# Band 0's steps between the tap steps of the second offset round, and the clamp of four bands on GpSimd

**Trace summary.** The page is one execution under the profiler, slowest core; times in us unless marked ns, Lnnn a source line. Parts: engine busy times, 40 slices in busy tenths (PEclk is TensorE's granted clock), DMA queues, the critical chain, the costliest instruction groups (busy, mean ns, idle before and its releaser), DMA issues.

```text
span 549.5 us, 7188 instructions; the slowest of 8 cores (545.1 to 549.5 us)
## 1 busy us (share of the span) xinstructions
PE 478.4 (87%) x2324; PEld 289.8 (53%) x2324; DVE 325.3 (59%) x750; ACT 355.3 (65%) x833; POOL 114.7 (21%) x137
## 2 busy tenths in 40 slices
PE   0399989999767998789999989999998999999980
PEld 0343335455433454566666666654676666776660
DVE  3502376888985567777665886552556555556314
ACT  1255543334213234899998997675899999999723
POOL 1000004575512156442220322010100121000000
PEclk9999999999966999799999999999999999999996
DMA  8767625222000121111101110421111111221303
GB/s 185 206 152 163 155 54 119 55 66 75 13 0 3 37 77 43 50 44 39 46 26 46 45 45 27 133 64 34 50 53 48 45 46 46 55 58 42 146 0 123
DMA packets 17204, 37.27 MB, mean 68 GB/s; under 512 B 5889, under 2 KB 7957, under 8 KB 17032
## 3 DMA queue, kind: packets, MB, share of 16 engines
q1 hardware_dynamic: 17160, 36.74, 25.1%
HBM read 17.66 MB, written 6.65 MB: 44 GB/s over the span
## 4 chain that ended last, share of the span: by engine, by line
PE 46%; ACT 18%; issue 16%; DVE 10%; SPq 5%; DMA 2%; POOL 1%; ACTq 0%; POOLq 0%; DVEq 0%
PE pair L1759 8%; PE pair L1770 7%; ACT pair L1111 6%; PE pair L1742 6%; SPq L809 5%; PE pair L1803 5%; PE pair L1676 4%; PE pair L1713 4%; PE pair L1714 3%; ACT S L1115 3%; ACT sampled L1089 3%; PE pair L1786 2%; DVE xp L1355 1%; DVE S L1485 1%; ACT S L1121 1%
## 5 line engine op out<-in xcount | busy, mean ns | idle before, releaser
L1111 ACT ACTIVATE pair<-pair 121x560 f32<-121x560 f32 (+1 forms) x180 | 125.9, 700 | 21.1 <-PE pair L1803 20.6
L1485 DVE SCALAR_TENSOR_TENSOR S<-pair,S 121x280 f32<-121x280 f32 (+1 forms) x180 | 86.8, 482 | 88.6 <-ACT S L1115 76.1
L1759 PE MATMUL pair<-S,gT 121*128 121x225 f32 (+3 forms) x416 | 133.4, 405 | 2.2 <-DVE S L1495 0.9
L1770 PE MATMUL pair<-sampled,def_w 128*128 128x280 f32 (+2 forms) x378 | 123.6, 415 | 0.7 <-ACT sampled L1089 0.7
L1089 ACT ACTIVATE sampled<-pair 128x225 f32<-128x225 f32 (+2 forms) x208 | 85.6, 414 | 14.2 <-PE pair L1759 13.5
L1355 DVE SCALAR_TENSOR_TENSOR xp<-pair,gw,vp 128x448 f32<-128x448 f32 x119 | 78.0, 679 | 25.3 <-PE pair L1714 24.8
L1115 ACT ACTIVATE S<-pair 121x280 f32<-121x280 f32 (+1 forms) x180 | 80.5, 447 | 0.1
L1759 PEld LDWEIGHTS pair<-S,gT 121*128 121x128 f32 x416 | 68.6, 192 | 18.6 <-ACT sampled L1089 6.6
L1770 PEld LDWEIGHTS pair<-sampled,def_w 128*128 128x128 f32 x378 | 68.8, 189 | 16.4 <-ACT sampled L1089 5.0
L929 POOL TENSOR_TENSOR y_im<-y_im,xp 128x448 f32<-128x448 f32 x40 | 42.7, 1068 | 63.5 <-DVE xp L1361 58.8
L1803 PE MATMUL pair<-R,sel 101*121 101x280 bf16 (+1 forms) x180 | 42.5, 318 | 10.8 <-DVE S L1485 9.7
(11 more groups left out here) (165 smaller groups left out, 566.5 us busy)
## 6 DMA issues: line engine op xcount, KB each, us to landing
gT<-pixels SPq DMA_DIRECT2D x220, 55.0 KB
stage<-xp SPq DMA_DIRECT2D x48, 130.2 KB, 2.5
stage<-xp SPq DMA_DIRECT2D x72, 72.2 KB, 2.1
x<-in_x SPq DMA_DIRECT2D x2, 896.0 KB, 7.6
pixels<-sampled SPq DMA_DIRECT2D x10, 168.0 KB
out<-d_im SPq DMA_DIRECT2D x1, 1568.0 KB, 5.5
x<-in_x SPq DMA_DIRECT2D x2, 672.0 KB, 9.2
out<-vp SPq DMA_DIRECT2D x3, 448.0 KB, 3.5
```

The costliest lines, as they stand in the source:

```text
L1111: nc.scalar.activation(both, both, ACT.Abs).then_inc(ax_ready.sem, 1)
L1485: nc.vector.scalar_tensor_tensor(to, bank[2 * (q % 2) + 1][0:SRC, 0:columns(q // TAPS)], -1.0, to, ALU.add, ALU.mult).then_inc(p_ready.sem, 1)
L1759: mm(bank[BANKS["sample", i, k][0][0]][:, 0:nt * SIZE[b] * SIZE[j]], gT_of[i % 2][:, j, :], s_of(i)[:, t0:t0 + nt, :, START[j]:START[j] + ...
L1770: last = mm(bank[BANKS["conv", i, p][0][0]][:, 0:n], def_w[:, t, :], samples_of(i)[:, t, at:at + n], start=t == 0, stop=t == TAPS - 1)
```

**Starting point.**

| what | value |
|---|---|
| time, median of 3 runs | 551.46 us (550.14 to 570.87) |
| the profiled execution's own time | 551.3 us |
| its span, slowest core (core 4) | 549.5 us (cores 545.1 to 549.5) |
| TensorE busy | 478.4 us, 87% |
| ScalarE busy | 355.3 us, 65% |
| VectorE busy | 325.3 us, 59% |
| GpSimd busy | 114.7 us, 21% |
| clamp on ScalarE, L1121: band 0 to band 3 | 36 instructions |

**Task.**

```python
# block 0: involution-like local mixing, its weights from x and k
y = (patches * wexp).sum(axis=2)              # 9 taps, a weight for each pixel
out = y * a0 + k * a1;   x = x + out
# block 1
offset = conv3x3(gn(x), offset_w) + offset_b  # 18 channels: dy, dx for each of 9 taps
py = base_y + off[:, :, 0];  px = base_x + off[:, :, 1]
samp = sum over 4 corners of x[y, x] * (1 - |py - y|) * (1 - |px - x|)
out = einsum('bkhwc,ock->bohw', samp, weight);  x = x + relu(gn(out))
```

**Modification.**

- `work_order()`: one more chunk of image 1's tap products (chunk 3) stands beside the offset taps, in every step from the fourth on (before: in every second step). Chunk 3 no longer stands beside band 0.
- From the fourth tap step of round 1 on (`FIRST_STEP = 12` of 18), band 0's nine steps stand between the offset taps, one or two in each. The transposes of the pixels start three steps earlier.
- The reach of the offsets is taken at steps (0, 4) and (1, 1) (before (0, 1) and (0, 3)), and `d_mean` and `d_scale` of image 0 stand a few steps later.
- The move of the offsets of chunk 1, which band 0 reads, is issued first.
- The clamp of the first four bands moves from ScalarE (`relu(-p)`) to GpSimd (`max(-p, 0)`, `tensor_scalar` with two operations), one step behind the product as before.

```diff
+FIRST_STEP = 12
-ACT_CUTS = CHUNKS - EARLY
+POOL_CUTS = CHUNKS - EARLY
...
-    for c in range(EARLY):
+    for c in range(EARLY + 1):
         early += tap(1, c, *range(TAPS))
         early += [("y_relu", 1, c - 1)] if c else []
...
-    for i in range(len(OFF_ROUNDS)):
-        at(0, 1 + 2 * i, ("off_reach", 0, i))
-    for c in range(EARLY, CHUNKS):
+    at(0, 4, ("off_reach", 0, 0))
+    at(1, 1, ("off_reach", 0, 1))
+    for c in range(EARLY + 1, CHUNKS):
...
-    at(TILES + 2, 4, ("d_mean", 0))
-    at(TILES + 2, 5, ("d_scale", 0))
+    at(TILES + 2, 6, ("d_mean", 0))
+    at(TILES + 2, 8, ("d_scale", 0))
...
+    steps = len(OFF_ROUNDS) * TAPS
+    for u in range(steps):
+        i, t = divmod(u, TAPS)
+        out += [("off", 0, i, t)]
+        if u < PIX_GROUPS:
+            out += [("pixels", 0, u)]
+        if u < BESIDE_OFF:
+            out += [("rows", 1, u), ("weights", 1, u), ("w_low", 1, u)]
+        else:
+            beside_off = steps - BESIDE_OFF
+            v = u - BESIDE_OFF
+            out += early[v * len(early) // beside_off:(v + 1) * len(early) // beside_off]
+        if u >= FIRST_STEP:
+            for k in range((u - FIRST_STEP) * TAPS // (steps - FIRST_STEP), (u - FIRST_STEP + 1) * TAPS // (steps - FIRST_STEP)):
+                out += step(0, k)
+        if t == TAPS - 1:
+            out += [("off_split", 0, i)]
+    out += step(0, TAPS)
+    for g in range(1, BANDS + 1):
...
-            move_offsets(0, 0, parts_of[0], R_of[0])
+            move_offsets(0, 0, parts_of[0], R_of[0], (1,))
+            move_offsets(0, 0, parts_of[0], R_of[0], (0, 2, 3))
...
+            def cut(q):
+
+                pool.wait_ge(p_ready.sem, q + 1)
+                pool.tensor_scalar(s_tap(q), s_tap(q), -1.0, 0.0, ALU.mult, ALU.max).then_inc(s_ready.sem, 1)
...
+                elif stage_name == "step" and at[0] < POOL_CUTS and at[1]:
+                    cut(at[0] * TAPS + at[1] - 1)
...
-            def cut(q):
-
-                act.wait_ge(p_ready.sem, q + 1)
-                nc.scalar.activation(s_tap(q), s_tap(q), ACT.Relu, scale=-1.0).then_inc(s_ready.sem, 1)
-
...
-                if g < ACT_CUTS and t:
-                    cut(q - 1)
```

More of the change, by code:

```diff
@@ L337, in work_order, with step @@
     at(TILES + 2, 2, ("d_moments", 0))
-    at(TILES + 2, 4, ("d_mean", 0))
-    at(TILES + 2, 5, ("d_scale", 0))
+    at(TILES + 2, 6, ("d_mean", 0))
+    at(TILES + 2, 8, ("d_scale", 0))
     for i in range(FINISH):
         at(TILES + 3 + i // 3, 1 + 3 * (i % 3), ("finish", 0, i))
-    for g in range(BANDS + 1):
+    def step(g, t):
+        return [("step", g, t), *beside.get((g, t), [])]
+    steps = len(OFF_ROUNDS) * TAPS
[17 more added lines that the diff above has]
+    for g in range(1, BANDS + 1):
         for t in range(TAPS + 1):
-            out += [("step", g, t), *beside.get((g, t), [])]
+            out += step(g, t)
     out += [("d_moments", 1), ("d_mean", 1), ("d_scale", 1), *[("finish", 1, i) for i in range(FINISH)]]
@@ L1089, in read_sample @@
                 nc.scalar.activation(samples_of(i)[:, t0:t0 + nt, at:at + n], src, ACT.Copy,
-                                     scale=1.0 if i < ACT_CUTS else -1.0).then_inc(slot_read.sem, 1)
+                                     scale=1.0 if i < POOL_CUTS else -1.0).then_inc(slot_read.sem, 1)
             def read_conv(i, p):
@@ L1490, in cut @@
                 to = s_tap(q)
-                if q == ACT_CUTS * TAPS:
+                if q == POOL_CUTS * TAPS:
                     dve.wait_ge(s_ready.sem, q)
@@ L1515, in step @@
                     product(q)
-                if ACT_CUTS <= g < BANDS and t:
+                if POOL_CUTS <= g < BANDS and t:
                     cut(q - 1)
```

**Estimate beforehand.** It took TensorE to bound the offset taps, band 0's steps to run almost alone, and ScalarE to limit band 2, with TensorE close behind. Gains of 4 + 2.5 - 0.5 = 6 us gave 545.5 us, between 539 and 552.

**Effect.** The kernel now needs 4.7% more time.

The changed kernel takes 576.66 us (median, 576.46 to 577.17) against 550.98 us for the kernel before in the same session: a ratio of 1.047, with a 95% interval of 1.045 to 1.049. It is 25.7 us slower. The profiled execution has a span of 575.0 us on its slowest core, core 6.

What follows compares the result with a forecast made beforehand.

Steps and rivals of the forecast that it cites:

- ScalarE would be relieved by about 4.6 us of a band: First four bands: clamps of 509 ns each leave ScalarE, which was the limit in band 2; some 4.6 us a band.
- the 2.5 us counted for all nine: Bands 1 and 2: gain from relieving ScalarE, out of 3.0 us of TensorE idle time, before TensorE becomes the limit.
- A clamp on GpSimd would take 0.4 to 1.0 us: First four bands: length of one clamp on GpSimd, estimated from its 558 ns cast of 448 columns.
- Nine clamps and six adds would fit a band of 14 to 16 us, "barely": GpSimd in the first four bands: clamps plus six adds of 1.07 us make 10 to 15 us a band.
- A last clamp behind an add would cost 0.5 us in all: Band ends: TensorE's samples wait for a last clamp queued behind an add on GpSimd; 0.5 us taken off the gain.
- The new order would win 4 of 9 us of idle time and low clock: Offset taps and band 0: wins 4 us of 5.5 us TensorE idle time plus at most 3.5 us of low clock.
- The other side: First four bands: GpSimd becomes the limit, samples start 2 to 3 us late, 554 us; slower by over 2% had 0.03.

**Why the prediction was wrong.**

It forecast 545.5 us, between 539 and 552; the kernel took 576.7, against 551.0 before. The main cause is the clamps on GpSimd: with them alone, in the old order, the kernel took 576.9 us. A band is 5 or 8 rows of image 0, with one clamp for each of its nine taps. TensorE cannot sample a band before its last clamp is done, and this clamp stands in GpSimd's queue between the adds of image 1. At the four points where TensorE asks for it, the heads, it stood still for 6.58, 6.26, 7.88 and 1.88 us, 22.6 us in all.

- **ScalarE would be relieved by about 4.6 us of a band, nine clamps of 509 ns.** The direction was right, the size was not. Over the whole span ScalarE's busy time fell from 355.3 to 345.5 us for 36 clamps, 9.8 us or 2.4 us a band, because its instructions overlap and one clamp filled only 0.27 us that nothing else filled. The relief was worth nothing while TensorE waited elsewhere. With four of nine clamps on GpSimd, and two adds in each band moved behind the last of them, the kernel took 549.7 us against 551.2. That is a gain of 1.5 us, beside the 2.5 us counted for all nine.
- **A clamp on GpSimd would take 0.4 to 1.0 us, from 558 ns for a cast of 448 columns.** This step failed first. It took 1.16 us for 280 columns and 1.71 for 448. A cast is no measure of a `tensor_scalar` there: with one operation in place of two it still took 0.92 and 1.32 us. The Trainium skill (GPSIMD Engine Reference, section 4.1 Engine selection) says that on GpSimd a one-input operation is roughly line-rate. The traces do not agree for this one: VectorE's clamp of 280 columns, of one operation, has a mean of 358 ns, GpSimd's with one operation 918 ns, 2.6 times as long.
- **Nine clamps and six adds would fit a band of 14 to 16 us, "barely".** This is the step that matters, and it failed twice. With the measured lengths the sum is 9 x 1.16 + 6 x 1.07 = 16.9 us, and 21.8 for the band of 448 columns, already too much. And a sum that fits is not enough: with only four clamps on GpSimd it is 11.0 us, and the kernel still took 559.5 us. The adds come late, because the first one takes a sum that VectorE forms behind the fourth product of nine. Before the change GpSimd already idled 6.39 us ahead of a band's first add, and 1.85 us behind it, and then ran five adds in a piece of 5.88 us that ended past the band's head. The later clamps went into that full half. With the clamp shortened to one operation, GpSimd's clamps became 9.9 us shorter in all and the kernel only 3.6 us.
- **A last clamp behind an add would cost 0.5 us in all.** It cost several times that. With four clamps a band on GpSimd, merely moving two adds behind the last clamp gained 9.8 us. With all nine there and the adds cut to 2 columns, 20.8 of the 26.5 us lost were gone (this run leaves out most of the sum of image 1). With the ninth clamp alone back on ScalarE, 9.2 us went. I put this down to the four clamps (5.2 us) and the four adds ahead of them (4.3 us), an estimate that the single heads do not bear out: they gained 0, 1.7 and 3.1 us.
- **The new order would win 4 of 9 us of idle time and low clock.** The order alone, with the clamps on ScalarE, took 556.9 us against 550.3, a loss of 6.6 us. TensorE's idle time in band 0 was its round trips over ScalarE and VectorE, and it did not go away with the steps' new place. With band 0's steps behind the offset taps but the rest of the new order kept, the time was the same, 556.8 us. So the loss lies in the rest, and most likely in one more chunk (8 rows) of image 1's tap products. They filled the gaps of band 0 before, and they were put where TensorE was full (19.50 of 19.50 us): the offset taps ended 5.7 us later, and band 0, without the products, was only 0.2 us shorter, with TensorE 9.01 of 16.50 us busy at a granted clock of 0.63. These products, the pixel transposes and the source loads were not run one by one, so their shares stay open. Where the steps were clumped as well, band 0's samples began 0.7 us earlier (233.15 against 233.83), and band 1's then waited 1.52 us for source loads. In the changed kernel the order's loss is hidden: bands 1 and 2 begin sampling at 257.8 and 284.3 us with the new order, and at 257.3 and 284.1 without it.
- **The other side, clamps over 1 us each, was named with 554 us.** The mechanism is the one that happened. It was priced at 2 to 3 us a head, where three heads waited 6.3 to 7.9 us, and it had too small a chance. One link of it did not show: late adds did not hold VectorE. VectorE waited for TensorE's products (9.6 us at the longest), which stood behind the stalled samples.

Contention between GpSimd and VectorE has only a small part in it. VectorE's product with the hat took 481 ns after and 482 before, its tap product 678 and 679; both read one tensor from TensorE's output. VectorE's sum of two products, which reads two tensors from SBUF, took 652 ns over the whole trace after and 626 before (32 of them, so 0.9 us in all). Three of the ten beside the four bands took 0.74 to 0.82 us in place of 0.62, all three while a clamp ran on GpSimd. The Trainium skill (GPSIMD Engine Reference, section 8 Key points) says that the two share their SBUF interfaces, with contention where a VectorE instruction is in a 2-port mode or has two SBUF inputs. These three agree with it, though with the shorter clamp of one operation two such sums kept their 0.62 us beside a clamp.

**What to carry to other kernels.**

Before work moves to an engine that is "21% busy", look at that engine's timeline within one period of the loop, not at its share: ask when its present work can start, when it ends, and what will stand ahead of the result that somebody waits for. In a queue that runs in order, put what is waited for ahead of what is not: here moving two adds of each band behind the last clamp was worth 9.8 us, where the shift of four clamps from ScalarE, with this done, was worth 1.5. And filler work beside a stretch of round trips cost nearly nothing there (0.2 us); with it moved to a stretch where TensorE was full, that stretch ended 5.7 us later, and the round trips stayed as long as they were. Last, the mean length of an instruction is not what an engine gets back when it goes: 36 clamps of 509 ns gave ScalarE back 0.27 us each.

**What the runs showed of the hardware.**

GpSimd's `tensor_scalar` on f32 took 1160 ns for 280 columns and 1706 for 448 with two operations, and 918 and 1323 with one. From the differences over 168 columns I estimate 3.3 and 2.4 ns a column. The add of two f32 tensors of 448 columns took 1074 ns, so a clamp with one input and a scalar was longer than an add with two inputs, at the same width, by 23% with one operation and 59% with two. ScalarE started its next instruction 0.33 us after a clamp of 0.43 us, before that clamp had ended.
